# A CIN tower on one core: a fourth split pair summed in place by a DMA, six shared product tiles, leftover lows by DMA

**Profile.** The page is one execution under the profiler, slowest core; times in us unless marked ns, Lnnn a source line. Parts: engine busy times, 40 slices in busy tenths (PEclk is TensorE's granted clock), DMA queues, the critical chain, the costliest instruction groups (busy, mean ns, idle before and its releaser), DMA issues.

```text
span 2190.0 us, 23317 instructions
## 1 busy us (share of the span) xinstructions
PE 2152.5 (98%) x6108; PEld 1156.5 (53%) x6108; DVE 1998.5 (91%) x974; ACT 1169.3 (53%) x4623; POOL 609.7 (28%) x418
## 2 busy tenths in 40 slices
PE   4999999999999999999999999999999999999998
PEld 1555555555555555555555555555555555555553
DVE  3999999999999999999999999999999999999982
ACT  1555555555655645645645645645645645645643
POOL 5565655655655655655000000000000000000000
PEclk9999999999999999999999999999999999999999
DMA  7766767766766767766656656656656656656630
GB/s 227 179 166 168 178 168 169 177 169 169 176 169 170 175 170 170 174 171 170 156 151 148 154 152 148 154 152 148 152 152 151 152 153 150 152 151 152 151 70 0
DMA packets 105725, 342.98 MB, mean 157 GB/s; under 512 B 19457, under 2 KB 19841, under 8 KB 105586
## 3 DMA queue, kind: packets, MB, share of 16 engines
q1 hardware_dynamic: 92562, 322.24, 59.6%
q0 software_dynamic: 13152, 20.60, 3.7%
HBM read 195.97 MB, written 12.59 MB: 95 GB/s over the span
## 4 chain that ended last, share of the span: by engine, by line
PE 96%; DMA 1%; ACT 1%; DVE 1%; POOL 0%; SPq 0%; issue 0%; ACTq 0%
PE ps L523 50%; PE ps L515 24%; PE ps L489 20%; PE ps L498 1%; PE ps L580 1%; DVE z L350 1%; ACT ps L404 0%; DMA x_arr<-x 0%; POOL gathered L264 0%; DMA rot<-field_rows 0%; DVE z_low L336 0%; PE ps L585 0%; PE ps L574 0%; PE ps L575 0%; DMA gathered<-in_table,row_no 0%
## 5 line engine op out<-in xcount | busy, mean ns | idle before, releaser
L350 DVE TENSOR_TENSOR z<-x_arr,rot 128x2048 f32<-128x2048 f32 x512 | 1154.3, 2286 | 115.2 <-PE ps L523 103.9
L523 PE MATMUL ps<-z,w_sb 128*128 128x512 f32 x2560 | 1143.4, 594 | 7.3 <-DVE z L350 7.2
L404 ACT ACTIVATE ps<-ps,b_sb 128x64 f32<-128x64 f32 x2048 | 597.9, 319 | 347.1 <-PE ps L515 347.0
L523 PEld LDWEIGHTS ps<-z,w_sb 128*128 128x128 f32 x2560 | 487.2, 190 | 547.4 <-issue 521.1
L404 ACT ACTIVATION_READ_ACCUMULATOR ps<-ps,b_sb 128x1 f32 x2048 | 492.2, 240 | 0.0
L264 POOL DMA_INDIRECT gathered<-in_table,row_no x256 | 449.8, 1757 | 104.1 <-issue 102.9
L436 ACT ACTIVATE z_high<-z 128x2048 fp32r<-128x2048 f32 x192 | 367.2, 1913 | 192.9 <-DVE z L350 192.7
L489 PE MATMUL ps<-z,w_sb 128*128 128x512 f32 x1024 | 460.4, 593 | 3.9 <-DVE z L322 3.9
L336 DVE TENSOR_TENSOR z_low<-z,z_high 128x2048 fp32r<-128x2048 f32 x192 | 438.9, 2286 | 6.3 <-ACT z_high L436 6.3
L515 PE MATMUL ps<-z_high,w_high 128*128 128x512 f32 x768 | 318.5, 495 | 0.0
L489 PEld LDWEIGHTS ps<-z,w_sb 128*128 128x128 f32 x1024 | 194.6, 190 | 224.7 <-issue 213.7
(11 more groups left out here) (32 smaller groups left out, 293.7 us busy)
## 6 DMA issues: line engine op xcount, KB each, us to landing
rot<-field_rows SPq DMA_DIRECT2D x256, 512.0 KB, 5.9
x_arr<-x SPq DMA_DIRECT2D x128, 512.0 KB, 7.7
x_arr<-x SPq DMA_DIRECT2D x256, 256.0 KB, 6.0
fields<-field_rows SPq DMA_DIRECT2D x63, 512.0 KB, 3.9
fields<-field_rows SPq DMA_DIRECT2D x63, 256.0 KB, 4.3
field_rows<-gathered POOLq DMA_DIRECT2D x62, 128.0 KB, 4.7
gathered<-in_table,row_no POOLq DMA_INDIRECT x256, 5.6
field_rows<-gathered POOLq DMA_DIRECT2D x62, 64.0 KB, 5.1
```

The costliest lines, as they stand in the source:

```text
L350: dve.tensor_tensor(z2[:, p % 4, :, :], x1_arr[:, k, 2 * ARR[p]:2 * ARR[p] + 2, :], rot[:, k, TILE[p]:TILE[p] + 1, :].to_broadcast([P, 2, N]),
L404: last = act.activation(ps[rows, half, at:at + D], ps[rows, half, at:at + D], ACT.Relu, bias=bias[rows, :], accum_out=sums[rows, e:e + 1])
L523: last = pe.matmul(ps[:, half, :], w2_sb[:, 2 * FULL.index(p) + a, :], z2[:, p % 4, a, half * HALF:(half + 1) * HALF], start=(begin and a ...
```

**Old kernel.**

| | before |
|---|---|
| time, median of 3 | 2191.86 us |
| profiled execution, time and span | 2191.64 us, 2190.0 us |
| PE busy | 2152.5 us (98%) |
| DVE busy | 1998.5 us (91%) |
| ACT busy | 1169.3 us (53%) |
| POOL busy | 609.7 us (28%), all in the first 19 of 40 slices |
| DMA, mean share and rate, 200 to 900 us | 0.68, 172 GB/s |
| DMA, mean share and rate, 1200 to 2000 us | 0.62, 151 GB/s |
| relu of layer 1 into `x1` (L397 ACT), mean of one | 1114 ns |
| spreading of `x1`, 256 KB copies, issue to landing | 6.0 us |
| granted TensorE clock | 0.998 |

**Task.**

```python
def cin_layer(h, h0, W, b):                   # W: [128, Hn * 32]
    Wr = W.reshape(128, h.shape[1], 32)
    x = einsum('bhd,bmd,ohm->bod', h, h0, Wr) + b[None, :, None]
    return relu(x)
e = stack([tbl_f[ids[:, f]] for f in range(32)], axis=1)      # [1024, 32, 64]
x1 = cin_layer(e, e, W1, b1)                  # 128 channels, sums over 32 x 32 products
x2 = cin_layer(x1[:, :64], e, W2, b2)         # sums over 64 x 32 products
z = sum(concatenate([x1[:, 64:], x2], axis=1), axis=-1)
h = relu(concatenate([z, dense_ctx], axis=1) @ W_top1 + b_top1)
y = relu(h @ W_top2 + b_top2) @ W_top3
```

**Patch.** Pairs 3, 5 and 7 are split as before; pair 0 is split in another way (`SUMMED`): ScalarE writes minus the rounded high half to `zs`, TensorE does the two high products with it (weights negated to match), then a DMA of GpSimd's queue adds the whole product tile to `zs` in place, which leaves the low half, and TensorE does the third product seven steps later. The leftover's low half is formed in the same way by a DMA, and VectorE's `low16` goes. Layers 1 and 2 share six product tiles in place of six of their own. The low step of pair 7 moves behind pair 0 of the next chunk. Each adding DMA has a 64-byte DMA ahead of it. Gathers come in halves of four between the adding DMAs, all through the program. ScalarE's sums of layer 1 are cut in two around a high step. Loads of the top weights move to the end, into `rot`.

```diff
-SPLIT = (2, 4, 6)
-PE_ORDER = (0, 1, 3, 2, 5, 4, 7, 6)
+SUMMED = (0,)
+SPLIT = (3, 5, 7)
+PE_ORDER = (1, 2, 3, 4, 5, 6, 0, 7)
+SLOT1 = (2, 3)
+SLOT2 = (0, 1, 4, 5, 2, 3, 5, 4)
...
-        z1 = sb("z1", [P, 2, 2, N])
-        z2 = sb("z2", [P, 4, 2, N])
+        z = sb("z", [P, 6, 2, N])
+        zs = sb("zs", [P, ND, 2, N], F32R)
...
+            def add_leftover(i, k):
+                pool.wait_ge(z5_minus_ready, 2 * i + k + 1)
+                gate(i, 3 * (k % 2))
+                pool.dma_start(z5_parts[64:128, :].bitcast(F32), z5, accum_op=ALU.add).then_inc(z5_low_here, 16)
+            def add_products(i, k):
+                for d, p in enumerate(SUMMED):
+                    pool.wait_ge(minus_used, ND * (2 * i + k) + d + 1)
+                    gate(i, 3 * (k % 2) + d + 1)
+                    pool.dma_start(zs[:, d, :, :].bitcast(F32), z[:, SLOT2[p], :, :],
+                                   accum_op=ALU.add).then_inc(summed_here[d], 16)
...
+            with pool.Fori(0, GROUPS - 2) as i:
+                add_leftover(i, 1)
+                add_products(i, 0)
+                pool.wait_ge(stored, 16 * STORES * (i + 1))
+                pool.wait_ge(row_ready, 2 * i + 5)
+                row_numbers(i + 2, 1)
+                gathers(0)
+                pool.wait_ge(rows_here, 16 * (JG * (i + 2) + JG // 2))
+                pool.wait_ge(row_ready, 2 * i + 6)
+                add_leftover(i, 2)
+                add_products(i, 1)
+                row_numbers(i + 3, 0)
+                gathers(1)
+                store_group(i + 2)
...
             def phase(i, k):                      # VectorE
+                products2(i, k, 0)
+                if exists(i, k, 1):
+                    low(i, k - 1, 2)
                 products16(i, k + 1)
                 products1(i, k + 1, 0)
-                products2(i, k, 0)
                 products2(i, k, 1)
                 products1(i, k + 1, 1)
-                low16(i, k + 1)
-                for p in range(2, PAIRS2):
-                    products2(i, k, p)
+                products2(i, k, 2)
+                products2(i, k, 3)
+                products2(i, k, 4)
+                low(i, k, 0)
+                products2(i, k, 5)
+                products2(i, k, 6)
+                low(i, k, 1)
+                products2(i, k, 7)
...
             def high16(i, k):                     # ScalarE
-                act.activation(z5_parts[0:64, :], z5[:], ACT.Copy).then_inc(z5h_ready, 1)
+                act.activation(z5_parts[64:128, :], z5, ACT.Copy, scale=-1.0).then_inc(z5_minus_ready, 1)
+                act.activation(z5_parts[0:64, :], z5, ACT.Copy).then_inc(z5h_ready, 1)
...
+            def minus(i, k, d):
+                p = SUMMED[d]
+                act.wait_ge(z2_ready, PAIRS2 * (2 * i + k) + p + 1)
+                if exists(i, k, 1):
+                    act.wait_ge(mm2_done, PAIRS2 * (2 * i + k - 1) + PE_DONE[p])
+                act.activation(zs[:, d, :, :], z[:, SLOT2[p], :, :], ACT.Copy, scale=-1.0).then_inc(minus_ready, 1)
...
             def phase(i, k):
+                minus(i, k, 0)
                 high16(i, k + 1)
                 if exists(i, k, 1):
                     sum2(i, k - 1)
                 high(i, k, 0)
                 relu1(i, k + 1)
+                sum1_begin(i, k + 1)
                 high(i, k, 1)
-                sum1(i, k + 1)
+                sum1_end(i, k + 1)
                 high(i, k, 2)
...
             def apart16(i, k):                    # TensorE
-                pe.wait_ge(z5_split, 2 * i + k + 1)
+                pe.wait_ge(z5h_ready, 2 * i + k + 1)
+                pe.wait_ge(z5_low_here, 16 * (2 * i + k + 1))
...
+            def pair2_minus(i, k, d):
+                if d == 0 and exists(i, k, 2):
+                    pe.wait_ge(sum2_done, 2 * i + k - 1)
+                pe.wait_ge(minus_ready, ND * (2 * i + k) + d + 1)
+                w = slice(2 * d, 2 * d + 2)
+                parts(i, k, [(w2_minus[:, w, :], zs[:, d, :, :]), (w2_low[:, w, :], zs[:, d, :, :])],
+                      begin=(d == 0)).then_inc(minus_used, 1)
...
+                if p in SUMMED:
+                    d = SUMMED.index(p)
+                    pe.wait_ge(summed_here[d], 16 * (2 * i + k + 1))
+                    last = parts(i, k, [(w2_high[:, 2 * d:2 * d + 2, :], zs[:, d, :, :])], end=(p == PE_ORDER[-1]))
...
             def phase(i, k):
                 pair1(i, k + 1, 0)
+                pair2_minus(i, k, 0)
                 pair2(i, k, PE_ORDER[0])
                 pair1(i, k + 1, 1)
                 apart16(i, k + 1)
                 for p in PE_ORDER[1:]:
                     pair2(i, k, p)
```

More of the change, by code:

```diff
@@ L40 @@
 ARR = (0, 0, 1, 1, 0, 1, 0, 1)
-SPLIT = (2, 4, 6)
-PE_ORDER = (0, 1, 3, 2, 5, 4, 7, 6)
-FULL = tuple(p for p in range(PAIRS2) if p not in SPLIT)
-NS = len(SPLIT)
+SUMMED = (0,)
+SPLIT = (3, 5, 7)
+PE_ORDER = (1, 2, 3, 4, 5, 6, 0, 7)
+PARTED = SUMMED + SPLIT
+FULL = tuple(p for p in range(PAIRS2) if p not in PARTED)
+NS, ND = len(SPLIT), len(SUMMED)
 SLOTS = 2
@@ L87, in build @@
         x1_arr = sb("x1_arr", [P, 2, 4, N])
-        z1 = sb("z1", [P, 2, 2, N])
-        z5 = sb("z5", [64, N])
+        z = sb("z", [P, 6, 2, N])
+        leftover = sb("leftover", [P, N])
+        z5, apart = leftover[0:64, :], leftover[64:128, :]
         z5_parts = sb("z5_parts", [P, N], F32R)
-        z2 = sb("z2", [P, 4, 2, N])
         z2_high = sb("z2_high", [P, SLOTS, 2, N], F32R)
         z2_low = sb("z2_low", [P, SLOTS, 2, N], F32R)
+        zs = sb("zs", [P, ND, 2, N], F32R)
         sums1 = sb("sums1", [P, EX])
@@ L99, in build @@
         w2_sb = sb("w2_sb", [P, 2 * len(FULL), O])
-        w2_high = sb("w2_high", [P, 2 * NS, O], F32R)
-        w2_low = sb("w2_low", [P, 2 * NS, O], F32R)
+        w2_high = sb("w2_high", [P, 2 * len(PARTED), O], F32R)
+        w2_low = sb("w2_low", [P, 2 * len(PARTED), O], F32R)
+        w2_minus = sb("w2_minus", [P, 2 * ND, O], F32R)
         b1_sb = sb("b1_sb", [P, 1])
@@ L111, in build @@
         bt2_sb = sb("bt2_sb", [P, 2])
-        h1 = z2[:, 0:2, :, :].rearrange("p a b n -> p (a b) n")
-        h2 = z2[:, 2, :, :]
-        staged = z2[:, 0, :, :].rearrange("p a n -> p (a n)")
+        h1 = z[:, 0:2, :, :].rearrange("p a b n -> p (a b) n")
+        h2 = z[:, 4, :, :]
+        staged = z[:, 0, :, :].rearrange("p a n -> p (a n)")
         w2_all = staged[:, 0:2 * PAIRS2 * O].rearrange("p (t o) -> p t o", o=O)
-        staged = z2[:, 1, 0, :]
+        staged = z[:, 1, 0, :]
         w1b_sb = staged[:, 0:4 * O].rearrange("p (t o) -> p t o", o=O)
-        w5_sb = z2[:, 1, 1, 0:O]
+        w5_sb = z[:, 1, 1, 0:O]
         w5_high = z2_high[:, 0, 0, 0:O]
-        y_sb = z1[0:1, 0, 0, :]
+        y_sb = z[0:1, 5, 0, :]
+        base_sb = z[:, 4, 0, 0:B // REPS + JG].bitcast(I32)
+        wt1a_sb, wt1b_sb = rot[:, 0, 0, 0:TOP1], rot[:, 0, 0, TOP1:2 * TOP1]
+        wt2_sb = rot[:, 0, 1, :].rearrange("p (t o) -> p t o", o=TOP2)
         ps1 = [ctx.enter_context(nc.psum_tensor(f"ps1_{s}", [P, 2, HALF], F32)) for s in range(2)]
@@ L135, in build @@
         stored0, stored = sem("stored0"), sem("stored")
-        fields_here = sem("fields_here")
+        fields_here, apart_here = sem("fields_here"), sem("apart_here")
         rot_here = [[sem(f"rot_here{s}_{j}") for j in range(2)] for s in range(2)]
-        z1_ready, z5_ready, z5h_ready, z5_split = sem("z1_ready"), sem("z5_ready"), sem("z5h_ready"), sem("z5_split")
+        z1_ready, z5_ready, z5h_ready = sem("z1_ready"), sem("z5_ready"), sem("z5h_ready")
+        z5_minus_ready, z5_low_here = sem("z5_minus_ready"), sem("z5_low_here")
         z2_ready, high_ready = sem("z2_ready"), sem("high_ready")
         low_ready = sem("low_ready")
+        gate_passed = sem("gate_passed")
+        minus_ready, minus_used = sem("minus_ready"), sem("minus_used")
+        summed_here = [sem(f"summed_here{d}") for d in range(ND)]
         mm1_done, mm2_done = sem("mm1_done"), sem("mm2_done")
@@ L182, in _, with load_fields, load_apart @@
             sp.wait_ge(feat_zero, 1)
[L183 to L190, removed]
+            sp.dma_start(feat_b[0:DENSE, :], dense).then_inc(dense_here, 16)
+            for dst, src in ((wt3_sb, wt3), (bt1_sb, bt1), (bt2_sb, bt2)):
+                sp.dma_start(dst[:], src).then_inc(dense_here, 16)
+            def load_fields(i, k, dst=fields[:]):
+                sp.dma_start(dst, window(i, k, 0, step=0)).then_inc(fields_here, 16)
+            def load_apart(i, k):
+                sp.dma_start(apart, window(i, k, 0, count=APART, step=0)).then_inc(apart_here, 16)
             def load_rot(i, k, t):
@@ L214, in _ @@
             load_fields(0, 0)
+            load_apart(0, 0)
             for t in range(4):
                 load_rot(0, 0, t)
-            sp.wait_ge(fields_here, 32)
-            load_fields(0, 1, dst=x1_arr[:, 1, 0:2, :])
+            sp.wait_ge(fields_here, 16)
+            load_fields(0, 1, dst=x1_arr[:, 1, 0, :])
```

(183 more changed lines are left out.)

39 lines of the change are left out of this document (16 added, 23 removed).

**Forecast.** TensorE was taken as the bound, its work per chunk falling 0.63 us from 32.91 to 32.28, 40 us over 64 chunks: 2191.9 - 40 + 1 = 2153 us, 8 times in 10 between 2146 and 2188.

**Outcome.** New time over old: 0.9938, so faster.

The kernel after takes 2178.57 us, the median of 9 runs (2169.33 to 2185.90), against 2191.86 us (2189.69 to 2193.44). The ratio is 0.9938, 95% interval 0.9922 to 0.9954: faster by 13.3 us, where 39 were forecast.

What follows compares the result with a forecast made beforehand.

Steps and rivals of the forecast that it cites:

- 30.1 us, 2.2 under the period: Tightest loop, through x_arr: TensorE 12.6 us, relu 1.1, two copies about 8.3, then VectorE; claimed to fit under TensorE's 32.28 us.
- way to slower: Adding DMAs stretch x_arr copies by 3.85 us, loop 34.0 us, time about 2260 us; slower by over 0.2% given 0.16.
- GpSimd's gathers have slack: On GpSimd: the gathers, spread over the whole run, were claimed to have slack; no size given.
- the start and the tail change by a microsecond or two: Before and after the steady chunks: claimed to change by only a microsecond or two.
- the 23 it had: Pair 0's adding DMA: third product comes about 23 us behind the first two; two 512 KB copies in sequence would take 15.4.

**Why the prediction was right in direction and wrong in size.**

The forecast was 2153 us, with a range from 2146 to 2188; 2178.57 were measured. Faster is right, and so is the mechanism of the gain. TensorE bounds the kernel, a fourth split pair saves 0.63 us per chunk, and a chunk that nothing disturbs takes 32.28 us, as forecast, in place of 32.91. Over 62 chunks that would have been 38.8 us. Two terms of the sum were wrong, and the 26 us that are missing are theirs: 14.7 us of late chunks (18 of 62, in which TensorE waited and the step was longer than 32.33 us) and 14.5 us of start, less 3.4 us that the end gained.

**The main cause is the place of x_arr's landing in VectorE's order.** The change puts pair 0 of the next chunk, which needs x_arr, and the low step of pair 7 ahead of the next chunk's layer 1. With only that order turned (leftover and first layer-1 pair, low step, then pair 0) and everything else of the change kept, the kernel takes 2156.74 us: 21.8 us of the 25.6 come back, the start is 9.2 us shorter, and the late chunks fall from 14.7 us to 3.5, although single copies still take 11.4 us.

**The step that failed: "30.1 us, 2.2 under the period".** The forecast added up one loop per chunk: apart16, with which TensorE ends layer 1, ScalarE's relu, the x_arr copies, four steps on VectorE up to the next layer-1 pair, and TensorE up to the next apart16. The loop was the right one; its copies were mis-sized. The forecast took 7.7 us, the median of the two copies, plus 0.6 for the issue, so x_arr would land 0.47 + 1.1 + 8.3 = 9.9 us behind the beginning of apart16. But VectorE needs the second copy, which is issued later and lands later, a median of 11.7 us behind the first apart16 instruction, or 11.15 behind apart16 in the chain, which begins 0.56 later. From the landing to the next layer-1 pair on TensorE a late chunk shows 646.15 - 637.79 = 8.36 us, and from there to the next apart16 TensorE needs 3.70 + 5.30 + 3.43 = 12.43 once it has waited. The loop is 11.15 + 8.36 + 12.43 = 31.9 us, 0.3 under the period and not 2.2. The longest landing, 14.46 - 0.56 = 13.9, makes it 34.7; the step behind that copy was 34.47. All 15 chunks whose second copy landed over 12.2 us behind the first apart16 instruction, half a microsecond over the median, made the step late; of the other three late ones two waited for the leftover's sum and one was over by 0.1 us. The kernel before had the signs of it: its second copy landed 12.0 us behind apart16 while rows were gathered and 11.2 afterwards. There it cost nothing, since layer 1 stood ahead of it.

**What carries the copies over the edge is the sum of two loads.** The forecast's way to slower had the adding DMAs stretch the copies by half in every chunk. That was too much: 18 of 62 chunks waited, and the median copy took 7.6 us as before (7.7). And it left the second load out. With the adding DMA cut to a sixteenth the longest copy took 9.3 us and the kernel 2164.8; with the gathers left out it took 9.0 us and the kernel 2162.9; with both, 11.5 us. The adding DMA, issued 7.5 us ahead of the copies, lands in the median 3.5 us behind their issue, without gathers 2.4 us behind it, and cut to a sixteenth 2.4 us ahead of it. The last load of rot ahead of the copies on SyncE's queue lands 4.1 us behind their issue, without gathers 2.8, and 0.3 us ahead of it with the small adding DMA (in the kernel before 0.4 behind). So the copies meet both the adding DMA and the loads that it has held up; which of the two stretches them more is not shown. "GpSimd's gathers have slack" is true of GpSimd and misses that they now run through the whole program beside the copies, where they used to end half way. The Trainium skill, in DMA: Bandwidth & Descriptors, section Queues, rings and completion order, says that each DMA engine takes turns between the queues it has work for. These runs agree in so far as less work on GpSimd's queue shortened the longest copies on SyncE's; the turns themselves no run here shows.

**The step that failed at the start: "the start and the tail change by a microsecond or two".** Apart16 of chunk 1 came 14.5 us later, 76.46 in place of 61.95. In the steady state VectorE works ahead; in chunk 0 it can't, and layer 1 of chunk 1 stood behind a product that waited for the first x_arr until 53.4 us. TensorE waited 16.1 us and did the next pair in 6.68 us in place of 3.43, at a granted clock of 0.50 to 0.73 (1.2 GHz of 2.4 at the lower end); the kernel before met the low clock too, in a pair of 6.41 us, so the loss is the waiting: TensorE's two waits before that pair are 2.80 and 16.12 us, where the kernel before had 1.49 and 6.30. With the old order in chunk 0 alone apart16 of chunk 1 came at 66.64. Of the 4.7 us left over, 1.9 are order alone (two product steps and a full pair, 5.31 us, now stand where a full pair of 3.43 stood; the end gets it back), and about 2.8 are the leftover's sum, whose apart16 begins at 41.2 us in place of 38.4 since GpSimd issues eight gathers ahead of it.

**What held.** The adding DMA took 10.8 us of the 23 it had, VectorE's operations kept their 2.29 us and were 89% busy, and the end lost nothing. A smaller loss is the leftover's sum: in chunks 24, 36 and 60 (with the order turned in 4 and 48 too) it landed with TensorE waiting, some 3 us in all, and without the gathers in none.

**What to carry to other kernels.**

When work is reordered, ask of each wait not only whether it fits, but what stands behind it on the same engine: VectorE, which works its list in order here, handed a late landing on to everything that followed. For a loop with a DMA in it take the landing of the last copy behind the event that starts it, at its longest, not the median over a row of copies; the margin was a few tenths of a microsecond, and two loads, the adding DMA and the gathers, that were harmless one by one used it up. And walk the first chunk separately, where nobody works ahead yet.

**What was not expected.**

- A kernel on such an edge scatters: the nine runs lie 16.6 us apart (2169.3 to 2185.9), those of the kernel before 3.8, and with the order turned, the adding DMA made small or the gathers left out four runs each lie within 1.4 us.
- Four times, at chunks 24, 36, 48 and 60, GpSimd issued the leftover's adding DMA 4.1 us behind ScalarE's writing of what it needs (at chunk 36 that was written at 1203.49 us, and GpSimd began again at 1207.05), where the chunks between them take 1.2. The trace names no releaser. The same four chunks show it with the order turned and with the small adding DMA; without the gathers it came once, at chunk 33, and once for some 4 us ahead of pair 0's adding DMA. Why it comes every twelfth chunk stays open.
- An adding DMA of 1 MB from SBUF to SBUF took 10.8 us in the median, 9.7 without gathers beside it, against 7.6 for a plain 512 KB copy, and cost GpSimd 0.93 us to issue.
